# Landmark stage in halves of two pairs in another order, and value products in tiles of 64 columns

**Profile.** How to read it: one execution, slowest core, us unless ns; L and a number is a source line. 1 busy time by engine, 2 the same in 40 slices (tenths; PEclk the granted TensorE clock), 3 DMA queues, 4 the chain that set the end, 5 groups by cost and what they waited for, 6 DMA issues and landing times. The chain is left out here.

```text
span 1742.7 us, 43118 instructions
## 1 busy us (share of the span) xinstructions
PE 1346.0 (77%) x16382; PEld 1075.4 (62%) x16382; DVE 942.2 (54%) x2397; ACT 845.9 (49%) x2146; POOL 696.1 (40%) x792
## 2 busy tenths in 40 slices
PE   5898888994776767768899999799722984869970
PEld 2566666663444444444889889688622874759870
DVE  2665666674344443432678778688620551735542
ACT  1555555563445554443455555255423763646650
POOL 2443344442222222210547547122124277575436
PEclk9998999996667685679989889899855997989995
DMA  3000000001000000002700000111031332435432
GB/s 44 20 26 25 24 25 25 24 13 51 13 13 13 13 13 13 10 10 68 213 3 4 4 3 4 33 31 29 11 107 50 90 107 87 127 111 153 130 106 68
DMA packets 144441, 83.32 MB, mean 48 GB/s; under 512 B 39105, under 2 KB 139009, under 8 KB 144257
## 3 DMA queue, kind: packets, MB, share of 16 engines
q1 hardware_dynamic: 127616, 59.75, 12.4%
q0 software_dynamic: 8192, 16.79, 3.3%
q10 hardware_dynamic: 8448, 4.20, 0.8%
HBM read 35.60 MB, written 40.89 MB: 44 GB/s over the span
## 5 line engine op out<-in xcount | busy, mean ns | idle before, releaser
L1159 POOL TENSOR_TENSOR pi_base<-pi_wy,pi_lin 128x320 f32<-128x320 f32 x192 | 159.2, 867 | 155.2 <-ACT pi_lin L1124 155.2
L524 POOL TENSOR_TENSOR wa_sc<-wa_sc,wa_mx 128x1024 f32<-128x1024 f32 x64 | 121.7, 1901 | 205.7 <-DVE wa_mx L339 205.7
L1807 POOL DMA_INDIRECT x_sorted<-moe_vn,moe_idx x128 | 124.6, 974 | 126.6 <-DVE moe_idx L1730 88.5
L1753 DVE SCALAR_TENSOR_TENSOR moe_act<-moe_g,moe_ws,moe_sil 128x256 f32<-128x256 f32 x184 | 80.4, 479 | 163.6 <-ACT moe_sil L1603 156.2
L1815 POOL DMA_INDIRECT moe_gb<-y_sorted,moe_idx x128 | 122.7, 958 | 105.5 <-DMA y_sorted<-moe_yo 48.6
L1548 PE MATMUL moe_y<-moe_ws,moe_act 128*128 128x128 f32 x736 | 101.0, 282 | 51.3 <-DVE moe_yo L1760 51.2
L1548 PEld LDWEIGHTS moe_y<-moe_ws,moe_act 128*128 128x128 f32 x736 | 98.3, 197 | 59.5 <-DVE moe_act L1753 54.3
L1123 ACT ACTIVATE pi_w<-pi_ps 128x256 f32<-128x256 f32 x192 | 88.8, 462 | 86.8 <-PE pi_ps L1064 86.8
L1139 DVE SCALAR_TENSOR_TENSOR pi_cub<-pi_ps,pi_wy 128x320 f32<-128x320 f32 x192 | 94.4, 492 | 62.6 <-ACT pi_lin L1124 43.5
L1064 PE MATMUL pi_ps<-pi_wy 64*64 64x80 f32 x3072 | 111.5, 229 | 4.8 <-issue 4.8
L1070 PE MATMUL pi_ps<-pi_cub,pi_w 64*64 64x80 f32 x3072 | 111.3, 229 | 4.4 <-issue 4.4
(11 more groups left out here) (222 smaller groups left out, 3192.1 us busy)
## 6 DMA issues: line engine op xcount, KB each, us to landing
x_sorted<-pi_zeros SPq DMA_DIRECT2D x8, 1472.0 KB
moe_xr<-x_sorted SPq DMA_DIRECT2D x92, 128.0 KB
y_sorted<-moe_yo SPq DMA_DIRECT2D x92, 128.0 KB, 1.8
wa_x_in<-in_x ACTq DMA_DIRECT2D x16, 256.0 KB, 2.8
wa_kx<-wa_kT SPq DMA_DIRECT2D x256, 16.0 KB
q_scratch<-lm_qs SPq DMA_DIRECT2D x32, 128.0 KB
at_qT<-q_scratch SPq DMA_DIRECT2D x32, 128.0 KB, 2.0
out<-keep_t SPq DMA_DIRECT2D x32, 128.0 KB, 2.2
```

The source lines that it names most:

```text
L524: pool.tensor_tensor(sc[u][:, :, :], sc[u][:, :, :], mx[u][:, :].unsqueeze(2).to_broadcast([P, HEADS, E]), ALU.subtract).then_inc(s["sub_d ...
L1159: pool.tensor_tensor(base[i][:, :, :], wy[i][:, :, :], lin[i][:, :, :], ALU.subtract).then_inc(s[f"base_done{i}"], 1)
L1807: pool.indirect_dma_start(out=x_sorted[c][:, :], out_offset=bass.IndirectOffsetOnAxis(ap=idx[:, k, CT * c + T:CT * c + T + 1], axis=0), in ...
```

**Old kernel.**

| | before |
|---|---|
| time, median of 3 | 1759.75 us (1743.37 to 1763.45) |
| time of the profiled execution | 1744.47 us |
| its span | 1742.7 us |
| mean granted TensorE clock | 0.851 |
| busy: TensorE, VectorE, ScalarE, GpSimd | 1346.0, 942.2, 845.9, 696.1 us |
| landmark stage, 410 to 772 us: TensorE busy, granted clock | 251.16 us, 0.69 |
| attention stage, 1110 to 1250 us: TensorE busy, granted clock | 136.07 us, 0.99 |

**Task.**

```python
q_l = q.reshape(b, HEADS, M, l, DIM_HEAD).mean(3)
k_l = k.reshape(b, HEADS, M, l, DIM_HEAD).mean(3)
attn1 = jax.nn.softmax(jnp.einsum('bhid,bhjd->bhij', q, k_l), -1)
attn2 = jax.nn.softmax(jnp.einsum('bhid,bhjd->bhij', q_l, k_l), -1)
attn3 = jax.nn.softmax(jnp.einsum('bhid,bhjd->bhij', q_l, k), -1)
attn2_inv = moore_penrose_iter_pinv(attn2)
out = attn1 @ attn2_inv @ (attn3 @ v)
```

**Patch.** In the landmark stage p3T gets a second buffer; scores, maxima and exponentials are done in two halves of two pairs; the scores and maxima of image n are done in tick n (before: in tick n+1), its exponentials in tick n+1; the value products of an image are done one tick later, and hT of the next image is transposed at the end of a tick. The waits follow the new order. In the attention stage each value product of 128 weight columns becomes two of 64 columns, in two halves of the output partitions.

```diff
--- before.py
+++ after.py
@@ -642,7 +642,7 @@
         rs = [sb(f"rs{i}", [P, 2 * LP]) for i in range(2)]
         p3 = [sb(f"p3{i}", [P, LP, TOK]) for i in range(2)]
         p2 = [sb(f"p2{i}", [P, LP, LM]) for i in range(2)]
-        p3T = sb("p3T", [P, 2, 2, 2, P])
+        p3T = [sb(f"p3T{i}", [P, 2, 2, 2, P]) for i in range(2)]
         rsum, rmax, cmax = sb("rsum", [P, LP]), sb("rmax", [P, LP]), sb("cmax", [P, LP])
         yT = sb("yT", [P, P])
         cr, crr = sb("cr", [P, 2]), sb("crr", [P, 2])
@@ -693,11 +693,12 @@
 
         @block.tensor
         def _(pe):
-            def sims(n):
-                pe.wait_ge(s["qlx_done"], n + 1)
-                pe.wait_ge(s["k_done"], n + 1)
-                at_least(pe, s["pair_done"], LP * n)
-                for j in range(LP):
+            def sims(n, g):
+                if g == 0:
+                    pe.wait_ge(s["qlx_done"], n + 1)
+                    pe.wait_ge(s["k_done"], n + 1)
+                at_least(pe, s["pair_done"], LP * (n - 1) + 2 * g + 2)
+                for j in range(2 * g, 2 * g + 2):
                     r = slice(32 * j, 32 * j + 32)
                     m = pe.matmul(sim_ps[:, j, 0:LKEYS], qlx[n % 2][r, :, :].rearrange("p h m -> p (h m)"), kc[n % 2][r, :],
                                   start=True, stop=True)
@@ -711,8 +712,7 @@
                 m.then_inc(s["hT_ready"], 1)
 
             def transpose_p3(n, g):
-                if g == 0:
-                    pe.wait_ge(s["pair_done"], LP * n + LP)
+                pe.wait_ge(s["pair_done"], LP * n + 2 * g + 2)
                 at_least(pe, s["p3T_done"], 2 * n + g)
                 for jj in range(2):
                     for c in range(2):
@@ -722,7 +722,7 @@
             def column_sums(n):
 
                 pe.wait_ge(s["at_done"], n + 1)
-                pe.wait_ge(s["qlx_done"], min(n + 2, IMGS))
+                pe.wait_ge(s["qlx_done"], min(n + 3, IMGS))
                 at_least(pe, s["col_done"], n)
                 for jj in range(2):
                     for q in range(2):
@@ -737,50 +737,56 @@
                 pe.matmul(qk_ps[:, LKEYS:LKEYS + LM], w[:, 0:P], hT[n % 2][:, TOK:LKEYS], start=True, stop=True).then_inc(s["k_ready"], 1)
 
             def project_q(n):
+                at_least(pe, s["q_done"], n)
                 pe.matmul(ht_ps[:, TOK:2 * TOK], w[:, 0:P], hT[n % 2][:, 0:TOK], start=True, stop=True).then_inc(s["q_ready"], 1)
 
             def values(n):
                 pe.wait_ge(s["p3T_done"], 2 * n + 2)
                 at_least(pe, s["y_done"], n)
+                at_least(pe, s["v_done"], min(n + 3, IMGS))
                 for j in range(LP):
                     for c in range(2):
                         m = pe.matmul(v_ps[32 * j:32 * j + 32, 256:384], vals(n)[:, c, 32 * j:32 * j + 32],
-                                      p3T[:, j // 2, j % 2, c, :], start=(c == 0), stop=(c == 1))
+                                      p3T[n % 2][:, j // 2, j % 2, c, :], start=(c == 0), stop=(c == 1))
                 m.then_inc(s["yT_ready"], 1)
 
             def project_v(n):
                 at_least(pe, s["v_done"], n)
-                at_least(pe, s["y_done"], n - 2)
+                at_least(pe, s["yT_done"], n - 2)
+                at_least(pe, s["y_done"], n - 3)
                 for c in range(2):
                     m = pe.matmul(v_ps[:, P * c:P * c + P], hT[n % 2][:, P * c:P * c + P], w[:, 2 * P:3 * P], start=True, stop=True)
                 m.then_inc(s["v_ready"], 1)
 
             def transpose_y(n):
                 pe.wait_ge(s["yT_done"], n + 1)
-                at_least(pe, s["v_done"], min(n + 3, IMGS))
+                at_least(pe, s["y_done"], n)
+                pe.wait_ge(s["v_done"], min(n + 4, IMGS))
                 pe.transpose(v_ps[:, 384:512], yT[:, :], ident[:, :]).then_inc(s["y_ready"], 1)
 
             pe.wait_ge(s["c_loaded"], CONSTS)
+            transpose_h(0)
             for n in TICKS:
-                if live(n - 1):
-                    sims(n - 1)
-                if live(n):
-                    transpose_h(n)
                 if live(n - 2):
                     transpose_p3(n - 2, 0)
                 if live(n - 3):
-                    transpose_y(n - 3)
-                if live(n - 2):
-                    transpose_p3(n - 2, 1)
-                if live(n - 2):
-                    column_sums(n - 2)
+                    values(n - 3)
                 if live(n):
                     project_k(n)
                     project_q(n)
                 if live(n - 2):
-                    values(n - 2)
+                    transpose_p3(n - 2, 1)
                 if live(n):
                     project_v(n)
+                    sims(n, 0)
+                if live(n - 2):
+                    column_sums(n - 2)
+                if live(n - 3):
+                    transpose_y(n - 3)
+                if live(n):
+                    sims(n, 1)
+                if live(n + 1):
+                    transpose_h(n + 1)
 
         @block.vector
         def _(dve):
@@ -804,11 +810,12 @@
                 dve.wait_ge(s["rsum_ready"], n + 1)
                 dve.tensor_tensor(rmax[:, :], rmax[:, :], rsum[:, :], ALU.max).then_inc(s["rmax_done"], 1)
 
-            def maxima(n):
-                dve.wait_ge(s["sim_ready"], n + 1)
+            def maxima(n, g):
+                q = slice(2 * g, 2 * g + 2)
+                dve.wait_ge(s["sim_ready"], 2 * n + g + 1)
                 at_least(dve, s["pair_done"], LP * (n - 1))
-                dve.tensor_reduce(nm[n % 2][:, 0, :], sim_ps[:, :, 0:TOK], X, ALU.max, negate=True).then_inc(s["nm_ready"], 1)
-                dve.tensor_reduce(nm[n % 2][:, 1, :], sim_ps[:, :, TOK:LKEYS], X, ALU.max, negate=True).then_inc(s["nm_ready"], 1)
+                dve.tensor_reduce(nm[n % 2][:, 0, q], sim_ps[:, q, 0:TOK], X, ALU.max, negate=True).then_inc(s["nm_ready"], 1)
+                dve.tensor_reduce(nm[n % 2][:, 1, q], sim_ps[:, q, TOK:LKEYS], X, ALU.max, negate=True).then_inc(s["nm_ready"], 1)
 
             def scale_y(n):
                 dve.wait_ge(s["y_ready"], n + 1)
@@ -828,7 +835,7 @@
 
             def spread_ql(n):
                 dve.wait_ge(s["k_done"], n + 1)
-                at_least(dve, s["sim_ready"], n - 1)
+                at_least(dve, s["sim_ready"], 2 * (n - 1))
                 dve.tensor_tensor(qlx[n % 2][:, :, :], qk_ps[:, LKEYS:LKEYS + LM].unsqueeze(1).to_broadcast([P, 2, LM]),
                                   hmask[:, :].unsqueeze(2).to_broadcast([P, 2, LM]), ALU.mult).then_inc(s["qlx_done"], 1)
 
@@ -839,8 +846,6 @@
 
             def copy_y(n):
                 dve.wait_ge(s["yT_ready"], n + 1)
-                if n + 2 < IMGS:
-                    dve.wait_ge(s["v_ready"], n + 3)
                 at_least(dve, s["y_ready"], n)
                 dve.tensor_copy(yT[:, :], v_ps[:, 256:384]).then_inc(s["yT_done"], 1)
 
@@ -861,24 +866,24 @@
             for n in TICKS:
                 if live(n - 2):
                     reciprocals(n - 2)
-                if live(n - 3):
-                    scale_y(n - 3)
-                if live(n - 1):
-                    maxima(n - 1)
                 if live(n):
                     mean_h(n)
                 if live(n - 2):
                     row_sums(n - 2)
-                if live(n) and live(n + 1):
+                if live(n + 1):
                     norm(n + 1)
+                if live(n - 3):
+                    copy_y(n - 3)
                 if live(n):
                     spread_ql(n)
+                    copy_v(n)
+                    maxima(n, 0)
                 if live(n - 2):
                     column_max(n - 2)
-                if live(n - 2):
-                    copy_y(n - 2)
+                if live(n - 3):
+                    scale_y(n - 3)
                 if live(n):
-                    copy_v(n)
+                    maxima(n, 1)
 
             dve.wait_ge(s["rmax_done"], IMGS)
             dve.wait_ge(s["col_done"], IMGS)
@@ -898,13 +903,12 @@
 
             def copy_p3(n, g):
                 act.wait_ge(s["p3T_ready"], 2 * n + g + 1)
-                if g == 0:
-                    at_least(act, s["yT_ready"], n)
-                act.activation(p3T[:, g], pt_ps[:, :, :, :], ACT.Copy).then_inc(s["p3T_done"], 1)
+                at_least(act, s["yT_ready"], n - 1)
+                act.activation(p3T[n % 2][:, g], pt_ps[:, :, :, :], ACT.Copy).then_inc(s["p3T_done"], 1)
 
             def copy_k(n):
                 act.wait_ge(s["k_ready"], n + 1)
-                at_least(act, s["sim_ready"], n - 1)
+                at_least(act, s["sim_ready"], 2 * (n - 1))
                 at_least(act, s["kl_done"], n - 1)
                 act.activation(kc[n % 2][:, :], qk_ps[:, 0:LKEYS], ACT.Copy).then_inc(s["k_done"], 1)
 
@@ -913,13 +917,14 @@
                 at_least(act, s[f"q_stored{n % 2}"], 16 * (n // 2))
```

(28 more changed lines are left out.)

**Estimate beforehand.** The prediction saw a cycle through several engines bounding the landmark stage, and TensorE nearly full in the attention. Savings of 120 and 17 us, less 7 for filling and draining, gave 1,630 us, range 1,598 to 1,672 with eight chances in ten.

**After the run.** Faster: a run takes 9.5% less time than it did.

The kernel takes 1588.95 us after the change (median of 4 runs, 1582.69 to 1590.64), against 1755.31 us before (median of 4 runs, 1743.37 to 1763.45). The ratio is 0.905, with a 95% interval of 0.899 to 0.911.

What follows compares the result with a forecast made beforehand.

Steps and rivals of the forecast that it cites:

- The landmark loop is opened, and what is left is a loop over ScalarE of about 6.2 us: Landmark stage: the cycle through several engines opens, leaving exponentials, other ScalarE work, last scores, transpose and hand-overs, about 6.2 us.
- 7.2 us a tick, 120 us: Landmark stage: each of 32 ticks falls from 10.94 to 7.2 us, saving 120 us.
- the rising clock: Landmark stage: with fewer gaps, TensorE's granted clock may rise above 0.83; no saving was stated for it.
- 7 us taken off for longer filling and draining: Whole forecast: 7 us deducted from the 137 us of savings for longer filling and draining.
- Value products in 64-column tiles: Attention: 32 instructions take 1.4 us against 1.94 for 16, saving 0.5 us a tick, 17 us in all.
- The rival of non-overlapping products: Attention products fail to overlap, adding 62 us, and the landmark tick stays 10.9 us: about 1,820 us; slower had chance 0.02.
- The base: Whole kernel: 1759.75 us, the starting time used for the predicted savings.

**Why the gain was larger than predicted.**

What the change does to the landmark stage is the main cause of the measured outcome: with this part alone the kernel took 1609.38 us against 1754.65, and the stage 269.25 us against 405.56 before (271.61 in the whole change). Its new order opens a loop that ran through TensorE, VectorE and ScalarE in every tick. The prediction had that right. What failed is first the length that it gave the new tick, 7.2 us, where 6.71 was measured: it expected the remaining loop at ScalarE, priced TensorE at the reduced clock, and left the clock's return out of the sum. The other terms that missed are listed below.

The gain of the stage has three parts. The length of the stage splits them, taken in this order: 405.56 us before, 365.78 in the old order with TensorE's waits filled (39.8 less: the clock), 285.40 in the new order with the halves back to back (80.4 less: the order), 271.61 with the halves interleaved (13.8 less). Ticks, the time from one image to the next, show how each comes about.

- **The order.** With the granted clock held at 1.00 by filler matmuls, the old order needs 9.58 us a tick, the new order with the halves back to back 6.84 in most ticks. In the old order the scores of an image waited for all exponentials of the one before, the maxima for the scores, the token mean for the maxima, the key projection for the mean, and the exponentials came behind the key copy. In the kernel before, timeline, TensorE waits 1.35 us for the mean, which stands behind both maxima, and 1.46 us for the last exponential:

```profile
602.44 1.23 DVE L810 TENSOR_REDUCE lm_nm<-lm_sim 128x4 f32<-128x1024 f32 x1
...
603.58 0.41 DVE L811 TENSOR_REDUCE lm_nm<-lm_sim 128x4 f32<-128x256 f32 x1
604.02 0.42 DVE L825 TENSOR_REDUCE lm_hsum<-lm_hT 128x64 f32<-128x256 f32 x1
...
604.73 0.86 PE L736 MATMUL lm_qk<-lm_hT,lm_w 128*128 128x320 f32 x2 [1.35 <-DVE lm_hT L827]
...
610.43 0.82 PE L702 MATMUL lm_sim<-lm_kc,lm_qlx 32*128 32x320 f32 x8 [1.46 <-ACT lm_p L924]
```

  Taking the mean ahead of the maxima, with all else old, cut the shortest recurring tick by 1.2 to 1.3 us, to 8.28 us, at a granted clock of 0.90. The rest of the 2.74 us comes from the rest of the reordering, which was not taken apart further.
- **The clock.** The old kernel's ticks, after the first two, were between 9.58 and 12.24 us long, 10.94 on average, because TensorE, which waited for other engines several times in each tick, was granted the lower of its two levels (1.2 and 2.4 GHz) for part of the time: 0.71 of the full clock on average over 240 us. Filling TensorE's waits with useless matmuls gave the clock 1.00 and made the kernel 2.7% faster (1706.08 against 1751.57 us). With the change one wait of 0.59 us is left in a tick, and the clock stays at 0.98 to 1.00 by itself. Which of the old waits cost the clock is not shown: with the halves back to back one of 1.35 us was left, and the clock was 1.00 as well. The Trainium skill, "TensorE: Matmul & The Clock Gate", Part 1, states that a throttled clock is the default and that activity releases it; the run with fillers agrees, since more matmuls in the same order raised the clock from 0.71 to 1.00.
- **The interleaved halves.** They cut the tick from 6.84 to 6.48 us. With the halves back to back VectorE takes all maxima of an image just when the next image's hT is ready, and starts the token mean 0.90 us after the copy of hT has ended; with the halves interleaved half of the maxima is done earlier, and the mean starts 0.15 us after the copy. That gives 0.75 us. TensorE gives 0.41 of it back: the scores of two pairs take as long as those of four, 0.81 against 0.82 us, and the time from the key projection to the next transpose of hT grows from 4.01 to 4.42 us. In the old order the same halves brought no gain: 1763.81 us against 1751.57.

The points of the prediction, one by one:

- *The landmark loop is opened, and what is left is a loop over ScalarE of about 6.2 us.* The opening is right, and the tick is 6.48 us. The loop left is another: transpose of hT, its copy on ScalarE, the token mean on VectorE, then TensorE's own work without a gap up to the next transpose. In the trace after the change it is 2.06 us from a transpose (565.58) to the key projection (567.64), and 4.42 more to the next transpose. ScalarE is not on it with its exponentials: it is idle 1.18 us in the tick shown, until the transpose of hT has come. So the 6.2 us lie near the measured tick by luck.
- *7.2 us a tick, 120 us.* This term was mis-sized: it measured 6.71 us on average. The prediction held TensorE's 6.97 us, read at a granted clock of 0.83, to be a second limit. At the full clock TensorE is busy 57.62 of 64 us, 5.8 us a tick. It had named the rising clock, but did not put it into the sum. The stage gained 133.95 us, not 120.
- *7 us taken off for longer filling and draining.* They did not come: the part of the stage outside the 32 stores of q took 66.3 us before (405.56 less 339.26) and 63.5 after (271.61 less 208.07).
- *Value products in 64-column tiles: 1.4 us for 32, 0.5 us a tick, 17 us in all, at most 0.7 a tick by VectorE.* Mis-sized as well. The 32 instructions took 1.13 us where the 16 had taken 1.94, and the tick went from 4.49 to 3.79 us, just the 0.70 us that VectorE had left. The stage gained 23.5 us. The estimate came from eight instructions of the window attention in 0.41 us, 51 ns each. That was a misreading: this row is what a view that ends at 228 us shows of a longer group. The whole group, in the kernel before, is 32 instructions in 1.11 us, 35 ns each, and so are the 32 of the attention now:

```profile
227.79 1.11 PE L238 MATMUL wa_o<-wa_vx,wa_pT 128*64 128x18 f32 x32 [1.61 <-ACT wa_pT L430]
```

- *The rival of non-overlapping products, about 1,820 us,* did not happen. The Trainium skill, "TensorEngine Tiling (Array Packing)", Key Properties, says that different tiles can load weights and multiply in parallel; the trace agrees, with 35 ns an instruction, where those with 128 columns of weights took 121 ns (16 in 1.94 us). Half the columns alone, without overlap, would give about 60 ns by an estimate from the 121.
- *The base.* 1759.75 us was used as the base for savings read in a profiled execution of 1744.47 us. That is 15 of the 41 us of the miss. The rest is 14 of the landmark stage, 7 of the deduction and 6.5 of the attention, less 4 that other stages took more, and 2 for the profiled execution after against its median. The timed runs of the old kernel lie between 1733.82 and 1763.45 us and those of the new one between 1582.69 and 1590.64. Of 13 old ones beside the experiments, the shortest, 1733.82 us, had a mean granted clock of 0.863, the longest, 1761.97 us, one of 0.831. So a part of the old time may well have been a clock that varied from run to run, which the change removes: the old landmark stage took 405.56 us in one profiled execution and 412.22 in another, with the attention alone changed. How much of the 15 us this is was not measured.

The attention after, timeline, one tick: the value products end, and VectorE goes from operation to operation with no wait shown.

```profile
1021.84 1.13 PE L1254 MATMUL at_o<-keep_y,at_pT 128*64 128x34 f32 x32
...
1023.00 0.26 DVE L1282 RECIPROCAL at_rec<-at_o 128x16 f32<-128x16 f32 x1
...
1025.63 1.13 PE L1254 MATMUL at_o<-keep_y,at_pT 128*64 128x34 f32 x32
```

**What to carry to other kernels.**

When no engine is full, find the loop that closes each tick and count what stands in it; where a link can be moved out of it, the tick can shorten by up to that link (here 1.6 us of maxima moved, 1.2 to 1.3 us gained), until another loop sets the pace. Splitting work in halves helped here only after the order allowed it, and it cost TensorE time. Price a TensorE that waits in every tick at two clocks, since a reordering that shortens the waits may give the clock back too: fillers that fit into its waits tell the two apart in one run. Where wide weights meet a narrow moving side (128 against 34 columns), two column tiles of 64 can be quicker although they double the instructions; the next engine's idle time caps what that is worth.

**What the runs showed of the hardware.**

Some of VectorE's instructions on SBUF take longer while GpSimd works. In the old order GpSimd was idle when VectorE finished the token mean and normalised the next image; in the new one it works at that time. The same instructions of VectorE became longer. Before, timeline:

```profile
604.48 0.19 DVE L827 TENSOR_SCALAR lm_hT<-lm_hsum 128x64 f32<-128x64 f32 x1
...
604.78 0.16 DVE L805 TENSOR_TENSOR lm_rmax<-lm_rmax,lm_rsum 128x4 f32<-128x4 f32 x1
604.86 0.60 DVE L790 TENSOR_SCALAR lm_hn<-keep_t,keep_mean,keep_rr 128x128 f32<-128x128 f32 x2
```

After, with GpSimd's instructions beside them:

```profile
560.45 0.61 POOL L953 TENSOR_TENSOR keep_attn<-lm_p,lm_rs 128x256 f32<-128x256 f32 x1 [3.54 <-DVE lm_rs L804]
560.68 0.42 DVE L834 TENSOR_SCALAR lm_hT<-lm_hsum 128x64 f32<-128x64 f32 x1
...
561.02 0.64 POOL L959 TENSOR_TENSOR keep_t<-keep_t,keep_r 128x256 f32<-128x256 f32 x1
...
561.22 0.46 DVE L811 TENSOR_TENSOR lm_rmax<-lm_rmax,lm_rsum 128x4 f32<-128x4 f32 x1
...
561.60 1.00 DVE L796 TENSOR_SCALAR lm_hn<-keep_t,keep_mean,keep_rr 128x128 f32<-128x128 f32 x2
...
561.74 0.78 POOL L961 TENSOR_TENSOR keep_t<-keep_t,lm_b_out 128x256 f32<-128x256 f32 x1
```

A maximum of four columns grew from 0.16 to 0.46 us, the two normalisations from 0.60 to 1.00, and the scaling of the mean, which lies on the loop, from 0.19 to 0.42. Each ends just after the GpSimd instruction beside it: the scaling at 561.10 and GpSimd at 561.06, the maximum at 561.68 and GpSimd at 561.66, the normalisations at 562.60 and GpSimd at 562.52. The clock of TensorE is not the cause: in the old order with fillers, at 1.00, the scaling took 0.20 us. The reduction of hT, also on SBUF, did not grow beside GpSimd: 0.42 us before, 0.37 after. An instruction of VectorE that reads PSUM kept its length with GpSimd at work: the copy of yT took 0.29 us before and 0.28 after. The Trainium skill, "SBUF — State Buffer", Who interferes with whom, says that GpSimd's ports are one of VectorE's two pairs, and that when both engines need this pair, whichever issues first has it for its whole instruction; the lengths and ends here fit that. No run moved GpSimd's work away, so what it costs the tick is open.
